# A graph network kernel whose second table is projected within the laps, and whose passes end at the last possible group

### What is the reference?

```python
# layer 1 (per direction)
proj = jnp.einsum('ni,rio->rno', feat, W)
m = proj[etypes, src_idx] + bias
m = m * norm_per_edge[:, None]
return segment_sum(m, dst_idx, num_segments=n)
...
s = feat @ loop_weight
s = s + s + self_bias
return s + m_forward + m_backward
# layer 2
logits = z_src @ a_src + z_dst @ a_dst + e_feat @ a_e
e = jax.nn.leaky_relu(logits, ALPHA)
m = jax.ops.segment_max(e, dst, num_segments=N)
ex = jnp.exp(e - m[dst])
denom = jax.ops.segment_sum(ex, dst, num_segments=N)
alpha = ex / denom[dst]
h_out = jax.ops.segment_sum(alpha[:, None] * z_src, dst, num_segments=N)
```

### What was edited?

With E edges and NT tiles at most (E + NT x (size - 1)) / size groups can hold edges: 854 of 858, and 451 of 456 in the attention pass. The two turns after the last lap now have 8 groups instead of 12, and the attention pass's last turn has one group instead of six. The semaphores of the ring that miss a signal are raised by hand, and the counts that later passes wait for follow. The last six tiles of the second table (48 blocks) are projected in the last four laps, twelve blocks each, which are unrolled; no block is left for the turns behind the laps. In the backward pass the last step of the last but one tile's preparation comes after the last addition. In the attention pass three rings of six semaphores become one counting semaphore each.

```diff
+    LAST = (E + NT * (SIZE_M - 1)) // SIZE_M - LAPS * STRIP
+    FILLED = (E + NT * (SIZE - 1)) // SIZE
+
+    def landed_before(passes, q):
+
+        return passes * 16 * GROUP_M * (TURNS_M if q < LAST - RING else TURNS_M - 1)
...
-                    with eng.Fori(SORT_LAPS + 3, LAPS) as lap:
+                    with eng.Fori(SORT_LAPS + 3, FULL_LAP) as lap:
+                        one_lap(lap, False)
+                    for lap in range(FULL_LAP, LAPS):
                         one_lap(lap, False)
...
+                FULL_LAP = LAPS - 4
+                def block_of(lap, m):
+
+                    fixed = isinstance(lap, int)
+                    if m < 0:
+                        if fixed and lap == 0:
+                            return None
+                        lap, m = lap - 1, m + STRIP
+                        fixed = isinstance(lap, int)
+                    if fixed and lap >= FULL_LAP:
+                        b = (lap - FULL_LAP) * (STRIP // 3 * 2) + m // 3 * 2 + m % 3
+                        return (FULL_LAP + b // (2 * BLOCKS), b % (2 * BLOCKS)) if m % 3 < 2 else None
+                    g = block_at(m, fixed and lap == 0)
+                    return None if g is None else (lap, g)
...
                     def rest():
-                        for m in range(2 * RING):
+                        for m in range(LAST):
                             sum_group(LAPS * LAP + m // RING, m % RING)
-                            for g in tail_blocks(m):
-                                project_block(LAPS + g // (2 * BLOCKS), g % (2 * BLOCKS))
+                        pe.wait_ge(summed[LAST - 1 - RING], TURNS_M + 1)
+                        for q in range(LAST - RING, RING):
+                            pe.sem_inc(summed[q], 1)
...
-                            if m in (3, 5, 7, 9):
+                            if m in (3, 5, 7):
                                 prepare(LAPS, (m - 3) // 2)
-                        add(LAPS * LAP + 1, RING - 1)
+                        add(LAPS * LAP + 1, LAST - 1 - RING)
+                        dve.wait_ge(added[LAST - 1 - RING], 2 * TURNS_M + 1)
+                        for q in range(LAST - RING, RING):
+                            dve.sem_inc(matched[q], 1)
+                            dve.sem_inc(added[q], 1)
+                        prepare(LAPS, 3)
                         for k in range(4):
                             prepare(LAPS + 1, k)
...
-                    with eng.Fori(1, TURNS) as turn:
+                    with eng.Fori(1, TURNS - 1) as turn:
...
-                    for q in range(max(lag for _, lag in stages)):
+                    for i in range((TURNS - 1) * RING, FILLED + max(lag for _, lag in stages)):
                         for stage, lag in stages:
-                            if q < lag:
-                                stage(TURNS - 1, q - lag + RING)
+                            if i - lag < FILLED:
+                                stage((i - lag) // RING, (i - lag) % RING)
...
-                logit_made = ring_of_sems("logit_made")
+                logit_made = sem("logit_made")
...
-                            dve.wait_ge(maxed[q - 1], turn + 1)
-                        elif not isinstance(turn, int) or turn:
-                            dve.wait_ge(maxed[RING - 1], turn)
+                        if q or not isinstance(turn, int) or turn:
+                            dve.wait_ge(maxed, turn * RING + q)
```

More of the change, by code:

```diff
@@ L100, in gnn @@
     TURNS_BEFORE = (0, TURNS_M, 2 * TURNS_M)
-    LANDED_BEFORE = (0, 16 * GROUP_M * TURNS_M, 32 * GROUP_M * TURNS_M)
     SCATTER_STEPS = EC // (2 * HALF)
@@ L112, in gnn @@
     assert CW * SUPERS == EC and SUBS * SUB == CW and SUPERS % 2 == 0 and SORT_LAPS + 3 < LAPS
+    LAST = (E + NT * (SIZE_M - 1)) // SIZE_M - LAPS * STRIP
+    FILLED = (E + NT * (SIZE - 1)) // SIZE
+    def landed_before(passes, q):
+        return passes * 16 * GROUP_M * (TURNS_M if q < LAST - RING else TURNS_M - 1)
+    assert RING < LAST <= 2 * RING and (TURNS - 1) * RING < FILLED <= TURNS * RING
     assert TURNS_M == LAPS * LAP + 2 and NT == LAPS + 2 and STRIP == 2 * SUBS * LAP
@@ L944, in block_at @@
                     return m // 2 if m % 2 and m < 4 * BLOCKS else None
-                def tail_blocks(m):
-                    return range(4 * BLOCKS * m // (2 * RING), 4 * BLOCKS * (m + 1) // (2 * RING))
+                FULL_LAP = LAPS - 4
+                assert (NT - FULL_LAP) * 2 * BLOCKS == (LAPS - FULL_LAP) * (STRIP // 3) * 2
+                def block_of(lap, m):
[10 more added lines that the diff above has]
+                    return None if g is None else (lap, g)
                 @block.sync
@@ L993, in one_lap @@
                             stage(lap * LAP + m // RING, m % RING)
[L994 to L999, removed]
+                            there = block_of(lap, m - RING)
+                            if there is not None:
+                                copy_block(*there)
                     def rest():
-                        for m in range(2 * RING):
+                        for m in range(LAST):
                             stage(LAPS * LAP + m // RING, m % RING)
[L1004 to L1011, removed]
-                            for g in tail_blocks(m):
-                                copy_block(LAPS + g // (2 * BLOCKS), g % (2 * BLOCKS))
+                            there = block_of(LAPS, m - RING) if m < RING else None
+                            if there is not None:
+                                copy_block(*there)
+                        act.wait_ge(staged[(LAST - 1) % RING], TURNS_M)
+                        for q in range(LAST - RING, RING):
+                            act.sem_inc(staged[q], 1)
                     laps(act, one_lap, rest)
@@ L1055, in _ @@
                     for q in range(RING):
-                        pool.wait_ge(landed[q], LANDED_BEFORE[1])
+                        pool.wait_ge(landed[q], landed_before(1, q))
                 @block.vector
@@ L1192, in rest @@
                                 add(LAPS * LAP + (m // RING - 1), RING - 1)
-                        add(LAPS * LAP + 1, RING - 1)
+                        add(LAPS * LAP + 1, LAST - 1 - RING)
+                        dve.wait_ge(added[LAST - 1 - RING], TURNS_M + 1)
+                        for q in range(LAST - RING, RING):
+                            dve.sem_inc(matched[q], 1)
+                            dve.sem_inc(added[q], 1)
                     laps(dve, one_lap, rest)
@@ L1250, in one_lap @@
                             sum_group(lap * LAP + m // RING, m % RING)
-                            g = block_at(m, isinstance(lap, int) and lap == 0)
-                            if g is not None:
-                                project_block(lap, g)
+                            there = block_of(lap, m)
+                            if there is not None:
+                                project_block(*there)
                             if sorts and m % 3 == 2:
@@ L1410, in rest @@
                         load_x(LAPS + 1)
+                        act.wait_ge(staged[(LAST - 1) % RING], 2 * TURNS_M)
+                        for q in range(LAST - RING, RING):
+                            act.sem_inc(staged[q], 1)
                     laps(act, one_lap, rest)
@@ L1441, in _ @@
                     for q in range(RING):
-                        pool.wait_ge(landed[q], LANDED_BEFORE[2])
+                        pool.wait_ge(landed[q], landed_before(2, q))
                 @block.vector
@@ L1556, in sum_group @@
                     def sum_group(turn, q):
-                        pe.wait_ge(landed[q], turn * (16 * GROUP_M) + (turn0 + 1) * 16 * GROUP_M)
+                        pe.wait_ge(landed[q], turn * (16 * GROUP_M) + (landed_before(1, q) + 16 * GROUP_M))
                         pe.wait_ge(matched[q], turn + (turn0 + 1))
@@ L1587, in rest @@
                                 loop_product(LAPS)
+                        pe.wait_ge(summed[LAST - 1 - RING], 2 * TURNS_M + 1)
+                        for q in range(LAST - RING, RING):
+                            pe.sem_inc(summed[q], 1)
                         loop_product(LAPS + 1)
@@ L1782, in gnn @@
                 dropped = sem("dropped")
-                maxed = ring_of_sems("maxed")
+                maxed = sem("maxed")
                 prob_made = sem("prob_made")
                 prob_turned = sem("prob_turned")
-                probT_made = ring_of_sems("probT_made")
+                probT_made = sem("probT_made")
                 turn0 = TURNS_BEFORE[2]
@@ L1806, in staggered, with gather @@
                     begin()
-                    for q in range(max(lag for _, lag in stages)):
+                    for i in range((TURNS - 1) * RING, FILLED + max(lag for _, lag in stages)):
                         for stage, lag in stages:
-                            if q < lag:
-                                stage(TURNS - 1, q - lag + RING)
```

(44 more changed lines are left out.)

### What does the profiler show before the change?

One profiled execution on the slowest core, in us unless ns is written; L12 is line 12 of the kernel. 1 busy time (PEld: TensorE's weight loads), 2 busy tenths in 40 slices (PEclk: granted clock), 3 DMA queues, 4 the chain that ended last, 5 costly groups with the idle time before them and its releaser, 6 DMA issues. The chain is left out here.

```text
span 7653.5 us, 106718 instructions
## 1 busy us (share of the span) xinstructions
PE 5373.7 (70%) x19514; PEld 3464.7 (45%) x19514; DVE 4414.1 (58%) x12206; ACT 2447.1 (32%) x7784; POOL 5089.6 (67%) x5387
## 2 busy tenths in 40 slices
PE   7999777777777777665656566776666666666664
PEld 3443444444444444443434344444555555555553
DVE  8871777777433333554555544336666666666667
ACT  2333111111111111000000000005666666666666
POOL 0000777777777776777777777774777777777774
PEclk9999999999999998777777777668999999999998
DMA  4445444444444445555555553332333333333333
GB/s 158 153 168 189 138 147 147 146 147 146 149 149 157 152 152 162 152 147 150 145 149 148 148 138 113 111 111 83 106 105 106 106 106 106 106 106 105 106 106 101
DMA packets 431691, 1017.25 MB, mean 133 GB/s; under 512 B 161112, under 2 KB 227032, under 8 KB 406405
## 3 DMA queue, kind: packets, MB, share of 16 engines
q0 software_dynamic: 255552, 698.40, 32.7%
q1 hardware_dynamic: 119266, 187.63, 7.3%
q10 hardware_dynamic: 56800, 130.45, 4.8%
HBM read 791.00 MB, written 225.08 MB: 133 GB/s over the span
## 5 line engine op out<-in xcount | busy, mean ns | idle before, releaser
L1025 POOL DMA_INDIRECT gathered_f<-table_f,index x1716 | 1640.1, 956 | 705.6 <-issue 485.3
L1820 POOL DMA_INDIRECT gathered_z<-z_table,index x1824 | 1729.6, 948 | 563.8 <-issue 459.4
L1422 POOL DMA_INDIRECT gathered_b<-table_b,index x1716 | 1629.5, 950 | 551.5 <-issue 475.0
L1565 PE MATMUL ps_sum_b<-gathered_b,match_b 128*128 128x257 f32 x3432 | 1310.1, 530 | 804.8 <-DMA gathered_b<-table_b,index 568.3
L1565 PEld LDWEIGHTS ps_sum_b<-gathered_b,match_b 128*128 128x128 f32 x3432 | 819.2, 258 | 1282.3 <-issue 653.8
L1208 PE MATMUL ps_sum_f<-gathered_f,match_f 128*128 128x257 f32 x3432 | 975.9, 414 | 564.7 <-DMA gathered_f<-table_f,index 510.5
L1959 PE MATMUL ps_o<-gathered_z,probT 128*128 128x258 f32 x3648 | 1026.8, 430 | 389.3 <-ACT probT L1861 389.3
L1208 PEld LDWEIGHTS ps_sum_f<-gathered_f,match_f 128*128 128x128 f32 x3432 | 639.5, 199 | 952.0 <-DMA gathered_f<-table_f,index 521.2
L1475 DVE TENSOR_TENSOR acc_b<-acc_b,ps_sum_b 128x257 f32 x858 | 362.9, 423 | 1123.3 <-PE ps_sum_b L1565 1100.5
L1959 PEld LDWEIGHTS ps_o<-gathered_z,probT 128*128 128x128 f32 x3648 | 723.9, 208 | 591.8 <-issue 334.9
L1086 DVE TENSOR_TENSOR acc_f<-acc_f,ps_sum_f 128x257 f32 x858 | 362.7, 423 | 975.7 <-PE ps_sum_f L1208 955.5
(11 more groups left out here) (270 smaller groups left out, 5948.1 us busy)
## 6 DMA issues: line engine op xcount, KB each, us to landing
table_f<-acc_b ACTq DMA_DIRECT2D x98, 1024.0 KB, 4.2
table_b<-acc_b SPq DMA_DIRECT2D x98, 1024.0 KB, 4.6
feat_b<-in_edge_attr_dram SPq DMA_DIRECT2D x66, 781.2 KB
gathered_z<-z_table,index POOLq DMA_INDIRECT x1824
gathered_f<-table_f,index POOLq DMA_INDIRECT x1716
gathered_b<-table_b,index POOLq DMA_INDIRECT x1716
slots_sb_a<-sorted_f SPq DMA_DIRECT2D x456, 8.0 KB
z_table<-z_row SPq DMA_DIRECT2D x49, 129.0 KB, 2.1
```

The source lines that it names most:

```text
L1025: pool.indirect_dma_start(gathered[:, q, u, 0:D], None, rows_of_f, bass.IndirectOffsetOnAxis(ap=index[:, q, u:u + 1], axis=0)).then_inc(la ...
L1422: pool.indirect_dma_start(gathered[:, q, u, 0:D], None, rows_of_b, bass.IndirectOffsetOnAxis(ap=index[:, q, u:u + 1], axis=0)).then_inc(la ...
L1565: last = nc.tensor.matmul(ps_sum[:, q % SUM_BANKS, 0:COUNT + 1], match[:, q, u, :], gathered[:, q, u, 0:COUNT + 1], start=(u == 0), stop=( ...
L1820: pool.indirect_dma_start(gathered[:, q, u, 0:DENOM + 1], None, z_table.ap(), bass.IndirectOffsetOnAxis(ap=index[:, q, u:u + 1], axis=0)). ...
```

### How long did it take before?

| what | value |
|---|---|
| median of three runs | 7656.06 us |
| profiled execution | 7655.27 us, span 7653.5 us |
| TensorE busy | 5373.7 us (70%) |
| GpSimd busy | 5089.6 us (67%) |
| VectorE busy | 4414.1 us (58%) |
| ScalarE busy | 2447.1 us (32%) |
| DMA | 133 GB/s over the span |

### What was expected?

GpSimd's indirect gathers were taken to pace all three passes. Savings of 25 (attention), 29 (forward) and 5.5 us (backward) summed to 59.5 us, giving 7596.5 us, 8 times in 10 between 7586 and 7609.

### What happened to the run time?

Run time went down by 0.76%.

The changed kernel takes 7597.97 us (median of four, 7595.21 to 7598.76), the kernel before 7655.85 us (median of four, 7653.02 to 7661.83): 57.9 us less, a ratio of 0.9924 with a 95% interval of 0.9911 to 0.9936.

The account below looks back on a forecast made before the run.

Parts of the forecast that it names:

- Gathers pace the passes, 1.25 us each: All three edge passes: GpSimd's indirect gathers set the pace; a dropped gather saves about 1.25 us, twenty in attention 25.0 us.
- The forward pass's end: Projection inside the laps and eight gathers fewer: the next pass gathers near 3006 us, about 29 us earlier.
- Twelve blocks a lap fit between the gathers: Denser forward laps: twelve blocks in 18 groups should fit, as the old tail had sixteen in twelve with gathers keeping step.
- The backward pass's give-back: Backward pass's end: exposed x load, product and three additions cost 4.5 us of the ten saved, so 5.5 remain.
- Merged semaphores count as nothing: Attention pass: merging the semaphores was counted as worth nothing.
- The way to the other side: Four denser laps: TensorE falls behind, 76 instead of 45 us a lap, ending near 7721 us; slower by over 0.2%: 0.03.

### Why was the prediction right, and which terms were off?

The main cause of the 57.9 us is that the ends of the passes hold less work, and the next pass can't start before that work is done: groups that can't hold edges are no longer gathered there, and the last 16 projection blocks run between the gathers of the last laps instead of behind them. Two runs show the two large parts. With the attention pass's five edgeless groups put back the kernel took 7623.41 us, 25.4 us more. With the last 16 projection blocks put back behind the forward laps it took 7621.77 us, 23.8 us more, and the trace shows these as a forward drain (the time from the last gather to the next pass's first work) of 31.7 us instead of 7.9. With the edgeless groups of the first two passes put back, and the backward pass's preparation where it was before, it took 7614.62 us, 16.7 us more. The three add up to 65.9 us, more than 57.9, because they lean on each other: the four groups that the forward pass drops are worth their 10 us of gathers only when no projection follows them; with the projection behind the laps they brought an estimated 3 to 6 us.

The total was right: 7596.5 us were forecast, 7597.97 measured. That it came within 1.5 us is in part luck, since the misses of the terms nearly cancel: 25, 29 and 5.5 us were forecast for the attention, forward and backward pass, and the traces show 28.8, 26.4 and 4.9. Step by step:

- **Gathers pace the passes, 1.25 us each: right at the ends of the passes.** Twenty gathers put back in the attention pass cost 25.4 us where 25.0 were forecast, with the same 1.26 us a gather in every page. The step isn't 1.25 us throughout, though: the first thousand gathers of the forward pass come every 1.33 us before and after the change. The trace showed 28.4 us less for the attention pass from its second gather on. Of these, 1.7 us are the drain behind the last gather, 20.3 us in the trace before and 18.6 after. Those 1.7 us can't be put down to the change: the drain was 18.6 us with all groups put back, and 20.2 and 20.3 us in two kernels whose attention pass is the changed one. Where it is 20 us, one sum of a group behind the last gather takes 3.15 to 3.65 us (in the trace before at a granted clock of 0.52), where the others take 1.98 us.
- **The forward pass's end: the mechanism right, the size 2.6 us too large.** Forecast 29 us, measured 26.4 us at the next pass's first gather. The drain came out at 7.9 us; the forecast took 7.5 from the backward pass's end, though the two times of its sum, 2997.45 and 3006, leave 8.5. The closeness is partly chance, as the two ends hold different things behind the last addition: in the backward pass four steps of VectorE (2.3 us to the next block's first work), in the forward pass the change of blocks and the next pass's first index (2.4 us to its first gather). The last gather came at 3000.88 instead of 2997.45. Nearly all of those 3.4 us were there before the laps that the change makes dense: the 1021st gather starts at 2140.72 us, and at 2137.39 us in the trace before. In the four kernels of the experiments that gather also came 2.0 to 4.9 us later than in the one trace before. Whether that is the changed code or scatter between executions, no run here tells.
- **Twelve blocks a lap fit between the gathers: right.** Across 150 gathers of the last laps the step was 1.25 us before and after the change. With all 858 groups kept and twelve blocks in each of the last laps the forward drain was 7.4 us, so the dense laps alone remove the tail. The argument for it, that the old tail's gathers had kept their step, was weak: the gathers can run up to six groups ahead of the sums, so they show only late that TensorE falls behind. It had: in the trace before, five groups' sums start behind the last gather, the last of them 17 us after it.
- **The backward pass's give-back: foreseen, but the term was undersized and its parts were off.** 4.5 us were set against the 10.0, for the last tile's load of x, a product and three additions behind the final addition; the drain grew by 5.5 us (7.5 to 13.1). In the trace before, the product and four steps of VectorE already stood behind the last sum, so of that list only the load is new, with 2.7 us. The traces show three more parts: a wait of 0.8 us behind the last addition, 0.4 us for the step that moved behind it, and about 1.5 us because the three steps now wait for the whole product, 2.08 us at a granted clock of 0.50, where the old schedule had it done in 1.03 us beside the last addition. One run tried this: with the load of x moved ahead of the last addition the drain was 3.4 us shorter and the median 3.3 us lower. How the rest splits is read from the traces alone.
- **Merged semaphores count as nothing: right.** With them and all 456 groups the attention pass's gathers took 2280.2 us, with the rings of semaphores 2280.8.
- **The way to the other side, TensorE falling behind at its slow rate so that a dense lap takes 76 us instead of 45, didn't come.** With 36 gathers every 1.25 us a lap still took 45 us. The dense laps ran at a higher granted clock than the sparse ones (0.98 against 0.92 in the same stretch of two traces). The 3.23 us that were taken for a block at the slow rate were a mixture: the granted clock was 0.68 in the first half of that block and 0.50 in the second.

### What carries over to other kernels?

Where gathers set a pass's pace, look at what follows the last gather: work of other engines that fits between the gathers of earlier laps costs nothing there, and its full length behind them (23.8 us here for 16 blocks). Groups that can't hold data cost as much as full ones, so bound the loop by what can be needed; but shorten the end that bounds the pass first, as four dropped groups brought 3 to 6 us instead of 10 while the projection still ended it. When a tail is cut, check what else rode on the removed steps: here a load that waited for a step moved behind the last addition, and starting it earlier won 3.4 us.

### What did the runs show of the hardware that was not expected?

Twelve blocks a lap instead of eight cost TensorE less than the added blocks' own time. The windows of the stretch from 2810 to 2990 us (length; busy us of TensorE's products and weight loads, VectorE, ScalarE, GpSimd, with instructions; granted clock, DMA share, GB/s), first of the changed kernel with its dense laps:

```profile
2810.00:2990.00 180.00, 154.89 (x482) 90.31 (x481) 61.18 (x219) 43.49 (x121) 136.12 (x145) 0.98 0.55 179
```

and of the kernel with the tail behind the laps, in the same stretch:

```profile
2810.00:2990.00 180.00, 137.90 (x419) 83.07 (x418) 59.35 (x217) 33.95 (x105) 136.15 (x144) 0.92 0.49 155
```

The same stretch by kind of product (count | busy us, mean ns | idle before), first with the dense laps, then without:

```profile
L1246 PE MATMUL ps_table<-acc_b,xT 128*128 128x512 f32 x192 | 92.9, 608 | 0.0
L1227 PE MATMUL ps_sum_f<-gathered_f,match_f 128*128 128x257 f32 x290 | 75.9, 392 | 22.3 <-DMA gathered_f<-table_f,index 22.2
...
L1237 PE MATMUL ps_sum_f<-gathered_f,match_f 128*128 128x257 f32 x290 | 83.9, 423 | 42.1 <-DMA gathered_f<-table_f,index 41.8
L1256 PE MATMUL ps_table<-acc_b,xT 128*128 128x512 f32 x129 | 65.3, 629 | 0.0
```

63 more matmuls took only 17.0 us more, 270 ns each, although one of a block takes 470 ns even without a pause ahead of it (four in 1.88 us in these traces). The sums became faster: the same 290 matmuls were busy for 8.0 us less. The granted clock was 0.98 of 2.4 GHz with the dense laps (0.97 to 0.98 in the other three kernels with dense laps) and 0.92 without them (0.93 in the kernel before). TensorE was busy for 86% of the stretch in the one and 77% in the other, and its idle time ahead of the sums fell from 42.1 to 22.3 us; what had idle gaps before now holds blocks. The Trainium skill ("TensorE: Matmul & The Clock Gate", section "What's actually happening") says that a gate sets the array's clock by how busy it has recently been. The traces agree, 0.98 against 0.92. A forecast that prices extra products by their mean in the page before (608 ns for a block's matmul) is thus too dear, also because records overlap: here 192 of them with a mean of 608 ns were busy for 92.9 us, 484 ns each.
